# A two-feed-forward attention layer on one core: second feed-forward in two groups, its first tiles placed among the last steps of attention

## The chip, the cores and the metric

One Trainium2 chip, one of its cores. The metric is the device time of one execution in microseconds (us); lower is better. The engines are named as the profile names them: PE is TensorE (matmuls), PEld its weight loads, DVE is VectorE, ACT is ScalarE, POOL is GpSimd, SP the engine that mostly issues DMAs. An engine works through its own instructions in program order; engines wait for each other by semaphores.

## The reference, cut to what matters

```python
# x: (4, 512, 128) f32; 8 experts, hidden 512; 16 heads of 8
x = x + 0.5 * ffn(layernorm(x))      # first feed-forward
x = x + attn(layernorm(x))
x = x + 0.5 * ffn(layernorm(x))      # second feed-forward, same weights

def ffn(x):
    expert_id = argmax(x @ wr + br)                  # one expert for each token
    h = gelu(x @ w1[e] + b1[e]);  y = h @ w2[e] + b2[e]
    return y of the token's own expert

def attn(x):                                         # q, k1, k2, v = x @ W.T, 16 heads
    s1, s2 = q @ k1.T * SCALE, q @ k2.T * SCALE      # both causal
    a = softmax(s1) - sigmoid(lambda) * softmax(s2)
    a = a / max(sum(abs(a)), 1e-6)
    return (a @ v) @ Wo.T
```

## The kernel before, in words

**Feed-forward.** Each is done by expert, not by token. Routing norms a batch's 512 tokens, scores them against 8 experts, forms a one-hot choice (`OH`), ranks each token within its expert (`rank_pe`, `place_dve` to `slotu_dve`, L499 to L557) and scatters the normed rows to a table in HBM, `rows_by_expert`, by four indirect DMAs (`scatter_pool`, L567). `count_pe` counts the tokens of each expert (L599); `table_dve` (L603 to L645, four parts, 17 small VectorE instructions) works out which 128 rows and which expert each tile has; `pad` (L646 to L655) writes 128 padding rows behind each expert's last, eight DMAs at addresses read from memory. Then come tiles: `load_tile` (L666 to L682, one DMA of rows and one of 256 KB of w1), `turn_in_pe` (transpose, L689), `up_pe` (L698), `gelu_act` (L722), `down_pe` (L710), `result_dve` (L739) and `give_back_pool` (indirect DMA to `rows_by_token`, L744). `gather` (L753) fetches the results in order of tokens and `residual_dve` (L759) adds them to X. In a loop over t, PE does up(t), turn_in(t+1), down(t-1). A group of b batches needs 4b + 7 tiles, since no expert shares a tile. The first feed-forward has groups of batch 0 and of batches 1 to 3; the second has one group of all four, 23 tiles.

**Attention.** 16 heads are four quads of four heads for each of 4 batches, so 16 quads (NQ). Everything is laid out in numbered steps g, 11 steps (SLOTS) for a quad and 44 for a batch; `step_pe`, `step_act`, `step_dve`, `step_pool` and `step_sp` say what each engine issues in step g. A quad n passes through three passes: scores for the maxima (steps 11n to 11n+10; DVE maximum at L1258), scores transposed with the maxima subtracted and their exponentials (from 11n+17; PE L974, ACT L1122, sums L1005), and, when the logarithms of coefficients are back, a third pass of six units (`T_AT`, steps 11n+40 to 11n+46: `scaled_pe` L988, `scaled_act` L1131, `cut_scaled_pool` L1403, which sets the entries above the diagonal to zero by an affine select, and `greater_dve` L1285, the maximum of both exponentials), whose sums follow (`usum_pe`, L1018). The first two passes mask the diagonal by small matmuls of a mask (`mask_pe`, L939). The coefficients go as logarithms through PE, ACT and POOL (`log_pool`, L1434 to L1440) and two DMA stages on SP (`log_sp`, L1538 and L1542, step 11n+36). Three pairs of PSUM banks (`pair`) are handed round for scores; a single bank (`single`) serves projections, turns and routing.

**Beside the quads.** The next batch is normed, projected and split in three bf16 parts (`proj_act` L1160 and L1164, `rest`, `middle_act` L1169, `low`; steps 22, 27 and 30 of a batch, and those after). For a finished batch come `OUT_TURN`, `OUT_PROJ` (L1090), the addition to X (ACT copy L1233, POOL L1488), the norm (L433 to L448) and the routing of the second feed-forward (`ROUTE_NORM`, `ROUTE_SCORE`, `ROUTE_RANK`):

```python
T_AT = [40, 41, 42, 44, 45, 46]
USUM_AT = [45, 47, 48, 49]
OUT_TURN = FINISH + STEPS_B - SLOTS + 2                      # 90
OUT_PROJ, ROUTE_NORM, ROUTE_SCORE, ROUTE_RANK = OUT_TURN + 2, OUT_TURN + 9, OUT_TURN + 11, OUT_TURN + 19
STEPS = (BATCH - 1) * STEPS_B + ROUTE_RANK + 8               # 249
```

For the last quad (n = 15) the third pass is in steps 205 to 211; for the last batch add 132 to the offsets. The routing's DVE instructions stand in a step each. After the last step come `second_dve`, `second_pe` and so on: count, table, pads (four on SP, four on ACT), 23 tiles, four gathers, four residuals, four stores. W2 is loaded again by `load_second` (L281 to L285) after the last step of SP.

## Time and profile before

| | |
|---|---|
| device time, median of 3 runs | 687.03 us (681.62 to 698.1) |
| the profiled execution | 681.51 us |
| its span | 679.4 us |
| busy: PE, DVE, ACT, POOL | 539.5, 411.4, 366.2, 267.8 us |
| mean granted clock of TensorE | 0.908 |
| HBM read, written | 36.70 MB, 19.70 MB |

The span is from the first to the last instruction that the profile has; all times in the text are on it. A row of a timeline gives start, duration, engine, line, operation, output and input with shapes, how many instructions were merged, and in brackets how long the engine was idle before and whose end let it go on. A duration of merged instructions is from the first start to the last end, or their sum where they are apart. PEclk is the clock that TensorE was granted, in tenths of 2.4 GHz on the page and as a fraction in the windows; 0.50 is 1.2 GHz. Overlapping matmuls make the busy time of PE larger than the work in it.

### The profile page before, as it was taken

The numbers are of one execution on the slowest core, as the hardware profiler recorded it, in microseconds if no ns is written. First come the engines' busy times: TensorE is split into PE (matmuls) and PEld (weight loads), VectorE is DVE, ScalarE is ACT, GpSimd is POOL, SyncE is SP. The second block draws the span as 40 slices with busy tenths as digits, with TensorE's granted clock in tenths as the row PEclk, the third lists the DMA queues.
The fourth block names the chain that finished last, engine by engine and source line by source line (L and its number), as shares of the span: only waits on it lengthen the run. The fifth ranks groups of instructions, "written<-read, shape, count | busy, mean of one in ns | idle before, by whom it ended". The sixth has DMA issues, their size and how long they took to land.

```text
span 679.4 us, 15762 instructions
## 1 busy us (share of the span) xinstructions
PE 539.5 (79%) x5490; PEld 288.3 (42%) x5490; DVE 411.4 (61%) x858; ACT 366.2 (54%) x658; POOL 267.8 (39%) x468
## 2 busy tenths in 40 slices
PE   3457687778999899798999989989989885425991
PEld 3356676622443333343433333433333341215991
DVE  6524143296568789568788767796887365451332
ACT  1213345403876776766657767566577784203551
POOL 6753242301313335334242751450551547431552
PEclk9999799956999999988989979998999995756996
DMA  7947764730420110320100321001010002316764
GB/s 216 178 126 158 172 181 115 240 123 2 131 75 19 37 41 27 109 80 9 40 13 30 101 94 42 25 18 40 23 38 4 6 2 58 115 24 154 218 176 139
DMA packets 54009, 57.69 MB, mean 85 GB/s; under 512 B 8602, under 2 KB 38330, under 8 KB 53932
## 3 DMA queue, kind: packets, MB, share of 16 engines
q1 hardware_dynamic: 47940, 47.81, 25.5%
q0 software_dynamic: 2720, 5.59, 2.8%
q10 hardware_dynamic: 3272, 3.30, 2.5%
q8 instruction: 45, 0.74, 0.4%
q14 instruction: 32, 0.26, 0.1%
HBM read 36.70 MB, written 19.70 MB: 83 GB/s over the span
## 4 chain that ended last, share of the span: by engine, by line
PE 50%; DVE 19%; DMA 8%; ACT 7%; issue 6%; POOL 5%; SPq 4%; ACTq 1%; DVEq 0%; POOLq 0%
DVE NM L1258 9%; PE sums L1005 8%; PE pair L939 7%; PE pair L698 6%; PE pair L710 5%; PE sums L1018 5%; PE pair L958 5%; PE pair L974 5%; DVE arena L1285 4%; ACT arena L1131 3%; ACT arena L1122 3%; DMA rows_by_expert<-arena 2%; DMA arena<-rows_by_expert 2%; POOL arena L1403 2%; PE pair L988 2%
## 5 line engine op out<-in xcount | busy, mean ns | idle before, releaser
L1258 DVE TENSOR_REDUCE NM<-pair 128x2 f32<-128x1024 f32 (+3 forms) x176 | 196.5, 1122 | 84.5 <-PE pair L958 83.6
L1122 ACT ACTIVATE arena<-pair 128x1024 f32<-128x1024 f32 (+1 forms) x160 | 150.6, 943 | 52.2 <-PE pair L974 51.8
L1403 POOL TENSOR_SCALAR_AFFINE_SELECT arena<-arena 128x256 f32<-128x256 f32 (+1 forms) x96 | 69.2, 722 | 185.5 <-ACT arena L1131 185.3
L1285 DVE TENSOR_TENSOR arena<-arena 128x1024 f32<-128x1024 f32 (+1 forms) x96 | 103.6, 1083 | 17.1 <-POOL arena L1403 17.1
L722 ACT ACTIVATE arena<-pair,B1T 128x128 f32<-128x128 f32 x212 | 60.5, 368 | 78.2 <-PE pair L698 67.2
L1131 ACT ACTIVATE arena<-pair 128x1024 f32<-128x1024 f32 (+1 forms) x96 | 84.9, 891 | 21.0 <-PE pair L988 17.6
L1005 PE MATMUL sums<-arena,VE 128*32 128x128 f32 (+3 forms) x1024 | 95.2, 456 | 0.9 <-ACT oT L1185 0.9
L744 POOL DMA_INDIRECT rows_by_token<-arena,home x53 | 51.2, 965 | 92.7 <-DVE arena L739 92.5
L958 PE MATMUL pair<-stack 52*128 52x128 bf16 (+3 forms) x512 | 70.2, 324 | 1.8 <-DMA stack<-stacks 1.8
L974 PE MATMUL pair<-stack 58*128 58x128 bf16 (+3 forms) x512 | 67.3, 311 | 0.0
L710 PE MATMUL pair<-arena 128*128 x424 | 59.2, 284 | 8.3 <-ACT arena L722 3.5
L939 PE MATMUL pair<-maskb,identb 64*64 64x64 bf16 (+2 forms) x704 | 50.0, 222 | 19.4 <-DVE NM L1258 18.3
L698 PE MATMUL pair<-arena 128*128 128x128 f32 x424 | 61.3, 291 | 4.0 <-DVE arena L731 3.0
L698 PEld LDWEIGHTS pair<-arena 128*128 128x128 f32 x424 | 56.4, 206 | 6.8 <-issue 4.7
L710 PEld LDWEIGHTS pair<-arena 128*128 128x128 f32 x424 | 53.2, 197 | 11.3 <-issue 11.3
L939 PEld LDWEIGHTS pair<-maskb,identb 64*64 64x64 bf16 x704 | 25.3, 109 | 76.3 <-issue 34.6
L1018 PE MATMUL sums<-arena,ones 128*32 128x128 f32 (+3 forms) x512 | 53.0, 490 | 5.1 <-DVE arena L1285 4.9
L939 PE MATMUL pair<-maskTb,identb 64*64 64x64 bf16 (+2 forms) x704 | 48.7, 218 | 5.8 <-DVE NM L1258 2.4
L731 DVE COPY arena<-pair 128x128 f32<-128x128 f32 x53 | 15.4, 291 | 53.7 <-PE pair L689 53.6
L939 PEld LDWEIGHTS pair<-maskTb,identb 64*64 64x64 bf16 x704 | 24.7, 106 | 53.5 <-issue 22.6
L739 DVE TENSOR_TENSOR arena<-pair,arena 128x128 f32<-128x128 f32 x53 | 15.4, 291 | 48.2 <-PE pair L710 47.7
L689 PE MATMUL pair<-ident,arena 128*128 128x128 f32 x53 | 15.7, 296 | 31.7 <-DMA arena<-rows_by_expert 20.3
(199 smaller groups left out, 604.0 us busy)
## 6 DMA issues: line engine op xcount, KB each, us to landing
arena<-in_L_ffn_w_dram SPq DMA_DIRECT2D x53, 256.0 KB, 3.2
stack<-stacks SPq DMA_DIRECT2D x94, 96.0 KB
stacks<-parts SPq DMA_DIRECT2D x9, 384.0 KB, 2.6
arena<-rows_by_expert SPq DMA_DIRECT2D x53, 64.5 KB, 2.9
stacks<-parts SPq DMA_DIRECT2D x11, 256.0 KB, 2.9
arena<-rows_by_token SPq DMA_DIRECT2D x7, 256.0 KB, 3.4
stacks<-parts SPq DMA_DIRECT2D x11, 128.0 KB, 2.8
X<-in_L_attn_x_dram SPq DMA_DIRECT2D x4, 256.0 KB, 3.9
```

What stands on the lines that cost most here:

```text
L698: ins = pe.matmul(bank[2 + s][:, c * P:(c + 1) * P], W1[:, s3, c * P:(c + 1) * P], tinT[:, s, :], start=True, stop=True)
L710: ins = pe.matmul(bank[4 + s][:, 0:D], hidT[:, s, c, :], W2[:, bass.ds(e * (FC * D) + c * D, D)], start=c == 0, stop=c == FC - 1)
L939: pe.matmul(o[r, :, r], identb[r, r], mask[r, r].rearrange("p (a c) -> p a c", a=1).to_broadcast([64, n, 64]), start=True, stop=False, ski ...
L958: ins = pe.matmul(o[:, par, m * W:(m + 1) * W], stack[r, sl, 0, h, i * P:(i + 1) * P], stack[r, sl, 1 + st, h, 0:W], start=False, stop=Tru ...
L974: ins = pe.matmul(o[:, par, m * W:(m + 1) * W], stack[r, sl, 1 + st, h, j * P:(j + 1) * P], stack[r, sl, 0, h, j * P:SEQ], start=False, st ...
L1005: ins = pe.matmul(sums[32 * a:32 * (a + 1), j * P:SEQ], VE[:, n % 2, j, a, 16 - 16 * st:48 - 16 * st], exps(st, n)[:, J_AT[j] + a * W:J_AT ...
L1018: ins = pe.matmul(sums[32 * a:32 * (a + 1), j * P:SEQ], ones9[:, n // (NQ - 1), :], exps(0, n)[:, J_AT[j] + a * W:J_AT[j] + (a + 1) * W], ...
L1122: a_.activation(of_pars(st, h, len(items)), o[:, :, 0:len(items) * W], ACT.Exp).then_inc(pair_a, 1)
L1131: a.activation(E2C[:, u % T_SLOTS, 0:2 * cols].rearrange("p (b c) -> p b c", b=2), o[:, :, 0:cols], ACT.Exp).then_inc(pair_a, 1)
L1258: v.tensor_reduce(NM[:, n % 2].rearrange("p (b g i) -> p b g i", b=2, i=BPB)[:, :, at:at + m, w - 1], pair[:, AT_PAIR["s", g] % 3, :, 0:m ...
L1285: v.tensor_tensor(e1, e1, e2c, ALU.max).then_inc(u_d, 1)
L1403: pool.affine_select(out=e, in_=e, compare_op=ALU.is_ge, fill=0.0, base=0, pattern=[[0, m], [1, P]], channel_multiplier=-1).then_inc(cutc_ ...
```

## The change

- The second feed-forward has two groups: batches 0 to 2 (19 tiles) and batch 3 (11 tiles), 30 tiles.
- The 19 tiles of the first group stand inside the steps of attention (`TILES_WITH`): 4 in step 211 (the last unit of the last quad's third pass), 1 in 214 (after the last sums), 2 in 216, 2 in 223 (output projection), 1 each in 228 (scores), 230 (ranks) and 232 (count), and one each in 236 to 242. In a step they stand behind its other work.
- Their table is made in steps 189 to 192 (`TABLE_WITH`); all 8 pads are issued by SP in step 191, then SP waits for the last quad's sums and loads 4 tiles. The last group's table is in 233 to 236, its pads in 234 (SP, 4) and 234 and 235 (ACT, 4).
- W2 is loaded in step 185 of SP, not after the steps.
- Routing is drawn together: 10 steps from `OUT_TURN` to the count, DVE's seven score instructions in one step, its five place instructions in one.
- The addition of attention's output to X is one DVE instruction that reads PSUM (`single`); ACT's copy and POOL's addition are gone.
- Of a projection ACT makes one part only, not the full copy; `rest` is one DVE instruction that reads PSUM for all batches (before: for batch 0), and ACT no longer waits for `low`.
- For quads 14 and 15 (`MASKED_FROM`) the third pass is masked by `mask_pe`, and the affine selects on POOL are gone.
- At the end the three gathers of the first group are issued by ACT after the fourth tile of the last group, their residuals stand among its tiles, and one gather, residual and store remain behind it.

The diff, cut to its core:

```diff
-GROUPS = [[0], [1, 2, 3], [0, 1, 2, 3]]
+GROUPS = [[0], [1, 2, 3], [0, 1, 2], [3]]
+MASKED_FROM = NQ - 2
-OUT_PROJ, ROUTE_NORM, ROUTE_SCORE, ROUTE_RANK = OUT_TURN + 2, OUT_TURN + 9, OUT_TURN + 11, OUT_TURN + 19
-STEPS = (BATCH - 1) * STEPS_B + ROUTE_RANK + 8
+OUT_PROJ, ROUTE_NORM, ROUTE_SCORE, ROUTE_RANK = OUT_TURN + 1, OUT_TURN + 5, OUT_TURN + 6, OUT_TURN + 8
+ROUTE_COUNT = ROUTE_RANK + 2
+LAST_STEP, LAST_BATCH = (NQ - 1) * SLOTS, (BATCH - 1) * STEPS_B
+TILES_WITH = {LAST_STEP + T_AT[-1]: 4, LAST_STEP + USUM_AT[-1]: 1, LAST_STEP + USUM_AT[-1] + 2: 2, LAST_BATCH + OUT_PROJ: 2,
+              LAST_BATCH + ROUTE_SCORE: 1, LAST_BATCH + ROUTE_RANK: 1, LAST_BATCH + ROUTE_COUNT: 1,
+              **{LAST_BATCH + ROUTE_COUNT + 4 + k: 1 for k in range(7)}}
+TILES_END = max(TILES_WITH) + 1
+STEPS = TILES_END + 1
+TABLE_WITH = {LAST_BATCH - STEPS_B + ROUTE_COUNT + k: part for part, k in enumerate((1, 2, 3, 4))}
+PADS_WITH = LAST_BATCH - STEPS_B + ROUTE_COUNT + 3
+TABLE_LAST = {LAST_BATCH + ROUTE_COUNT + k: part for part, k in enumerate((1, 2, 3, 4))}
+PADS_LAST = LAST_BATCH + ROUTE_COUNT + 2
...
 def scaled_pe(pe, n, k):
+                if n >= MASKED_FROM:
+                    for par in range(2):
+                        mask_pe(pe, o[:, par, ...], maskTb, len(hs))
...
 def usums_at(g):   # new: the last quad's four sums all in the last sums' step
+                if g == LAST_STEP + USUM_AT[-1]:
+                    return [(NQ - 1, j) for j in range(BPB)]
...
 def step_pe(pe, g):
+                for t in tiles_at(g):
+                    if t == SECOND_A[0]:
+                        pe.wait_ge(maxed, NQ * SLOTS)
+                        pe.wait_ge(pair_a, len(TAKEN))
+                        turn_in_pe(pe, t)
+                    if t in SECOND_A:
+                        up_pe(pe, t)
+                    if t + 1 in SECOND_A:
+                        turn_in_pe(pe, t + 1)
+                    if t == SECOND_A[0] + 1:
+                        pe.wait_ge(w2_in, 16 * 2)
+                    if t - 1 in SECOND_A:
+                        down_pe(pe, t - 1)
...
 def proj_act(a, b, t):
-                if b >= 1:
-                    a.wait_ge(low_p, 3 * b + t)
-                first = a.mul(parts_of(b, t)[:, 0, :], o[:], scales[t])
-                if b == 0:
-                    first.then_inc(single_a, 1)
-                else:
-                    a.mul(full_of(b, t)[:], o[:], scales[t]).then_inc(single_a, 1)
+                a.mul(parts_of(b, t)[:, 0, :], o[:], scales[t]).then_inc(part_a, 1)
...
 def step_act(a, g):
+                if g == LAST_STEP + T_AT[-1]:
+                    a.preload_act_table_set("gelu_and_others")
+                if PADS_LAST <= g < PADS_LAST + 2:
+                    pad(a, 3, [2 * (g - PADS_LAST) + e for e in range(4, 6)])
+                for t in tiles_at(g):
+                    if t in SECOND_A:
+                        gelu_act(a, t)
...
 def step_dve(v, g):
+                    xb = X[:, b * BPB:(b + 1) * BPB, :]
+                    v.tensor_tensor(xb, xb, single[:].rearrange("p (j d) -> p j d", d=D), ALU.add).then_inc(single_a, 1)
...
+                for t in tiles_at(g):
+                    if t == SECOND_A[0]:
+                        v.wait_ge(b2_in, 16 * 2)
+                        turned_in_dve(v, t)
+                    if t + 1 in SECOND_A:
+                        turned_in_dve(v, t + 1)
+                    if t - 1 in SECOND_A:
+                        result_dve(v, t - 1)
+            def rest(v, b, t):
+                v.wait_ge(part_a, 3 * b + t + 1)
+                if b >= 1:
+                    v.wait_ge(low_p, 3 * b + t)
+                v.scalar_tensor_tensor(out=full_of(b, t)[:], in0=single[:], scalar=scales[t], in1=parts_of(b, t)[:, 0, :],
+                                       op0=ALU.mult, op1=ALU.subtract).then_inc(single_a, 1)
...
 def step_pool(pool, g):
-                if scaled_at(g):
+                if scaled_at(g) and scaled_at(g)[0] < MASKED_FROM:
                     cut_scaled_pool(pool, *scaled_at(g))
-                b = batch_at(g, ROUTE_RANK + 5)
+                b = batch_at(g, ROUTE_RANK + 2)
                 if b is not None:
                     done(pool, "rT", b)
                     routing.number_pool(pool, b)
                     routing.scatter_pool(pool, b, 1)
...
 def step_sp(sp, g):
+                if g == LAST_STEP + 20:
+                    sp.wait_ge(sums_p, NQ - 1)
+                    load_second(sp)
+                if g == PADS_WITH:
+                    pad(sp, 2, range(E))
+                    sp.wait_ge(sums_p, NQ)
+                    for t in SECOND_A[:TIN_SLOTS]:
+                        load_tile(sp, t, routing)
+                for t in tiles_at(g):
+                    if t + TIN_SLOTS in SECOND_A:
+                        load_tile(sp, t + TIN_SLOTS, routing)
+                if g == PADS_LAST:
+                    pad(sp, 3, range(E // 2))
...
 def second_act(a):
-            pad(a, 2, range(1, E, 2))
             for t in FFN2:
                 gelu_act(a, t)
+                if t == FFN2[3]:
+                    given_back(a, 2)
+                    for b in GROUPS[2]:
+                        gather(a, 2, b)
```

## Rows read from the trace of the kernel before

**Rows 1.** The page: busy time of each engine, and the granted clock in 40 slices.

```profile
PE 539.5 (79%) x5490; PEld 288.3 (42%) x5490; DVE 411.4 (61%) x858; ACT 366.2 (54%) x658; POOL 267.8 (39%) x468
...
PEclk9999799956999999988989979998999995756996
```

**Rows 2.** Windows: length, PE, PEld, DVE, ACT, POOL busy, clock, DMA share, GB/s.

```profile
300.00:400.00 100.00, 91.03 (x1011) 36.06 (x1005) 75.27 (x120) 67.72 (x98) 40.69 (x73) 0.94 0.15 46
560.00:580.00 20.00, 10.74 (x72) 2.46 (x70) 11.80 (x22) 8.91 (x14) 15.57 (x22) 0.55 0.32 88
580.00:600.00 20.00, 7.68 (x54) 3.98 (x47) 7.32 (x24) 2.94 (x5) 6.90 (x11) 0.67 0.18 59
600.00:620.00 20.00, 4.69 (x24) 3.79 (x23) 6.72 (x31) 0.96 (x3) 4.34 (x5) 0.50 0.32 72
640.00:660.00 20.00, 20.00 (x182) 20.00 (x181) 6.73 (x31) 11.73 (x42) 9.89 (x11) 1.00 0.75 206
```

**Rows 3.** Timeline of the expert tiles: TensorE at their start and in mid-run.

```profile
618.79 2.08 PE L698 MATMUL pair<-arena 128*128 128x128 f32 x8 [0.90 <-DMA arena<-in_L_ffn_w_dram]
...
627.62 0.61 PE L710 MATMUL pair<-arena 128*128 x4
...
655.05 1.06 PE L698 MATMUL pair<-arena 128*128 128x128 f32 x8
...
656.95 1.06 PE L698 MATMUL pair<-arena 128*128 128x128 f32 x8
```

**Rows 4.** Timeline, 570 to 585 us: the last quad's logarithms, third pass and sums.

```profile
570.14 0.31 SPq L1538 DMA_DIRECT2D logarithms<-lT  x1
...
573.43 1.36 PE L988 MATMUL pair<-stack 61*128 61x512 bf16 x6 [1.94 <-DMA stack<-logarithms]
...
574.14 4.26 ACT L1131 ACTIVATE arena<-pair 128x1024 f32<-128x1024 f32 x5 [4.02 <-PE pair L988]
...
575.59 4.94 POOL L1403 TENSOR_SCALAR_AFFINE_SELECT arena<-arena 128x256 f32<-128x256 f32 x5
...
584.46 0.58 ACT L1185 COPY oT<-sums 128x512 f32<-128x512 f32 x1 [2.48 <-PE sums L1018]
```

**Rows 5.** Timeline, 593 to 606 us: output, norm and ranks of the last batch.

```profile
593.55 0.58 ACT L1233 COPY obT<-single 128x512 f32<-128x512 f32 x1 [2.23 <-PE single L1090]
...
595.50 0.87 DVE L433 BATCH_NORM_STATS2 stats<-X 128x6 f32<-128x128 f32 x4 [7.28 <-POOL X L1488]
...
604.99 0.19 PE L531 MATMUL single<-seen,onesb 128*128 128x32 bf16 x1 [1.67 <-issue]
```

**Rows 6.** SP's queue in the timeline, and the landing pads in the chain.

```profile
607.64 4.68 SPq L654 DMA_DIRECT2D rows_by_expert<-rows_by_expert  x4
...
612.10 2.63 DMA rows_by_expert<-rows_by_expert
...
615.57 0.38 SPq L679 DMA_DIRECT2D arena<-rows_by_expert  x1
...
621.23 0.33 SPq L682 DMA_DIRECT2D arena<-in_L_ffn_w_dram  x1
```

**Rows 7.** Timeline of the end: last down-projection, gathers, last residuals.

```profile
665.23 1.15 PE L710 MATMUL pair<-arena 128*128 x8 [0.64 <-DVE arena L739]
...
669.84 2.04 SPq L753 DMA_DIRECT2D arena<-rows_by_token  x4
...
675.01 1.48 DVE L759 SCALAR_TENSOR_TENSOR X<-arena,X 128x512 f32<-128x512 f32 x2 [0.75 <-DMA arena<-rows_by_token]
```

**Rows 8.** Timeline inside attention: a scatter, a projection, and 553 to 556 us.

```profile
381.40 1.12 POOL L567 DMA_INDIRECT rows_by_expert<-xn_r,slotu  x1 [0.29 <-POOL xn_r L561]
...
392.49 0.60 ACT L1160 ACTIVATE parts<-single 128x512 bf16<-128x512 f32 x1 [2.02 <-POOL parts L1386]
...
553.82 0.69 DVE L1285 TENSOR_TENSOR arena<-arena 128x512 f32<-128x512 f32 x1 [1.13 <-POOL arena L1403]
...
555.20 0.55 SPq L1542 DMA_DIRECT2D stack<-logarithms  x2
```

More of the change, by code:

```diff
@@ L487, in copy_of @@
             def copy_of(self, b):
-                return self.part(b) if self.first < BATCH else 1
+                return self.copies[self.part(b)]
             def start_dve(self, v):
@@ L593, in build, with count_pe @@
         x_d = sem("ffn_x")
-        def count_pe(pe, routing, k):
+        def count_pe(pe, routing, k, o):
             last = GROUPS[k][-1]
             pe.wait_ge(routing.seen, last + 2)
-            pe.matmul(bank[7][:, 256:256 + E], onesb[:], seen[:, routing.part(last), :], start=True, stop=True).then_inc(count_p, 1)
+            return pe.matmul(o, onesb[:], seen[:, routing.part(last), :], start=True, stop=True)
         TABLE_AT = (0, 2, 7, 12)
@@ L620, in table_dve @@
             tiles = slice(FIRST[k], FIRST[k] + m)
+            if part == 0 and k < 2:
+                v.wait_ge(count_p, k + 1)
             if part == 0:
-                v.wait_ge(count_p, k + 1)
-                step(v.tensor_copy(cnt[:], bank[7][:, 256:256 + E]))
+                step(v.tensor_copy(cnt[:], cnt_sb[:] if k >= 2 else bank[7][:, 256:256 + E]))
                 step(v.tensor_copy(cnti[:, k, :], cnt[:]))
@@ L806, in batch_at, with counted_at, usums_at, tiles_at @@
                 return b if r == 0 and first <= b < BATCH else None
+            def counted_at(g):
+                return {LAST_BATCH - STEPS_B + ROUTE_COUNT: 2, LAST_BATCH + ROUTE_COUNT: 3}.get(g)
+            def usums_at(g):
+                if g == LAST_STEP + USUM_AT[-1]:
+                    return [(NQ - 1, j) for j in range(BPB)]
+                return [(quad_at(g, USUM_AT[j], NQ - 1), j) for j in range(BPB) if quad_at(g, USUM_AT[j], NQ - 1) is not None]
+            def tiles_at(g):
+                first = FIRST[2] + sum(n for at, n in TILES_WITH.items() if at < g)
+                return range(first, first + TILES_WITH.get(g, int(g == TILES_END)))
+            SECOND_A = range(FIRST[2], FIRST[3])
             def scores_at(g):
@@ L1048, in step_pe @@
                     scores_pe(pe, g)
-                for j in range(BPB):
-                    n = quad_at(g, USUM_AT[j])
-                    if n is not None:
-                        usum_pe(pe, n, j)
+                for n, j in usums_at(g):
+                    usum_pe(pe, n, j)
                 n = quad_at(g, TURN_MAX)
@@ L1325, in step_dve @@
                     norm.dve_apply(v, b, 0)
[L1326 to L1328 removed]
+                for t in range(3):
+                    b = batch_at(g + STEPS_B, NEXT_PROJ[t] + 1, 1)
+                    if b is not None:
+                        rest(v, b, t)
+                b = batch_at(g, OUT_PROJ + 1)
+                if b is not None:
+                    done(v, "out", b)
+                    xb = X[:, b * BPB:(b + 1) * BPB, :]
+                    v.tensor_tensor(xb, xb, single[:].rearrange("p (j d) -> p j d", d=D), ALU.add).then_inc(single_a, 1)
+                b = batch_at(g, OUT_PROJ + 1)
+                if b is not None:
+                    taken(v, "out", b)
                     routing.norm.dve_stats(v, b, 1)
[L1330 removed]
+                b = batch_at(g, OUT_PROJ + 3)
                 if b is not None:
@@ L1807, in second_dve @@
         def second_dve(v):
-            for part in range(4):
-                table_dve(v, 2, part)
-            v.wait_ge(b2_in, 16 * 2)
             turned_in_dve(v, FFN2[0])
```

141 lines of the change are left out of this document (63 added, 78 removed).

## The prediction

> **What bounds the kernel now.** I read the page's busy shares and clock line first [rows 1]: TensorE is busy 79% of the span, the others 39 to 61%, and the granted clock is low only near the start and in slices 33 to 36, which is 560 to 620 us. The windows then split the span [rows 2]. From 300 to 400 us TensorE is busy 91 of 100 us, so in the middle of attention it is the bound, and what other engines gain there is worth little. From 560 to 620 us it is busy 10.7 + 7.7 + 4.7 = 23.1 of 60 us, at a clock of 0.50 to 0.67 (mostly the 1.2 GHz level). From 640 us on it is busy all the time at 1.00. So three things end the kernel: TensorE until about 560, a serial chain of 60 us through all engines, then 23 expert tiles.
>
> A tile costs 1.90 us at the full clock, from one up-projection to the next (655.05 to 656.95) [rows 3]. At 1.2 GHz the eight up-projection matmuls take 2.08 us where they take 1.06 at 2.4, so such a tile costs about 3.9.
>
> The chain, in the order of the timeline: the logarithms of the last quad leave SP's queue at 570.1, its third pass starts on TensorE at 573.4 and its sums are copied at 584.5 [rows 4]; output projection, norm and scores follow until the ranks at 605.0 [rows 5]; pads (issued from 607.6), loads (615.6) and the first up-projection (618.8, rows 3) come after [rows 6]; the last down-projection ends at 666.4, the gathers are issued from 669.8 and the end is 679.4 [rows 7].
>
> **The change, part by part.** All sums are against the profiled execution: span 679.4, device time 681.5. The three runs have their median at 687.0, 0.8% above; I forecast on the profiled one's level, since that is where the rows are, and let the range cover the other. A difference of 2% (13.7 us) is about what a measurement of this kernel can tell from no change.
>
> The second feed-forward goes from one group of 23 tiles to groups of 19 and 11, 30 in all. The 7 more cost 7 x 1.90 = 13.3 us of TensorE unless they fall into idle time. Tiles 0 to 9 now stand between the third pass and the ranks, 10 to 18 behind the ranks, and 11 form the last group.
>
> *A, inside attention: -2 us.* ScalarE loses one 0.6 us copy at each of 9 projections, and no longer waits for GpSimd's "low" part there, which cost 2.02 us [rows 8] in each of two batches: at most 9 x 0.6 + 4.0 = 9.4. VectorE takes up a 512-column subtraction at each (0.69, priced by the 128x512 two-input row) and four such additions: 9.0 us in all, where it is busy 75 of 100 and mostly waits for TensorE. Routing steps in one block (seven of 0.2 us) instead of one per step hold up a maximum by about 1 us, a few times. The scatter of four indirect DMAs, each 1.12 us and some 0.3 of issue [rows 8], moves ahead of the last triangle cut of a quad and delays it by 5; after the last scores step this is plain delay (C). Bounds -8 and +3; near -2, since TensorE is the bound here.
>
> *B, the last quad's logarithms wait in SP's queue: +5 us.* SP now issues all 8 pads for the first group at step 191, then waits for them and loads 4 tiles, and only at step 201 sends the logarithms. It is free after the previous quad's logarithms at 555.8 [rows 8]. Four pads took 4.68 us of its queue, 1.38 apart, so eight take 10.2: 566.0. They land 2.63 later [rows 6], 568.7; then four tile loads take what they took before, from 614.8 to 621.6, 6.8: 575.5. The logarithms were issued at 570.1, so +5.4. Even without the queue they would be later than before: the scatter holds the cut that VectorE waited for at 553.8 [rows 8] until 559, and TensorE, ScalarE's copy and the coefficients follow it by 3. Masking by TensorE frees GpSimd for the logarithms and gives back 2 to 4. Bounds 0 and +7; I take 5. Queued behind: the third pass, and with it everything.
> On this the Trainium skill says the opposite (DMA: Bandwidth & Descriptors, "Issuing engines are not separate DMA queues"): spreading issues over engines saves only sequencer time, usually small beside the DMA. By that, pads on one queue would cost nothing and B would be near 0. In the rows the sequencer's 4.68 us exceed the 2.63 of landing, so I go by the rows.
>
> *C, third pass with four tiles: +7.5.* Masks by TensorE (4 small matmuls per unit) take GpSimd's 4.94 us of cuts [rows 4] out of the chain, one step per unit; ScalarE's exponentials, 4.26 + 0.6 for six units, then set the pace, and end 6.0 after the start. Then tiles 0 to 3 run before TensorE, ScalarE and VectorE go on. In the old profile this block takes 618.8 to 628.7 plus the first turn, 10.8 [rows 3], starting at the low clock; the clock may rise earlier here, I take 9.7. VectorE's last two maxima stand behind the third result, and the four sums end 2.8 later. 6.0 + 9.7 + 2.8 = 18.5, where it took 584.4 - 573.4 = 11.0 [rows 4]: +7.5. Bounds +5 (full clock) and +10.
>
> *D, from the sums to the ranks: +15.* This took 584.4 to 605.0, 20.6 us [rows 4, 5]. The direct addition by VectorE saves 1.95 - 0.7 = 1.3 [rows 5]. Tile 4 stands ahead of ScalarE's copy: +2.3. Tiles 5 and 6 end in VectorE results that stand ahead of the finishing steps: +4.0. Tiles 7 and 8 stand ahead of the residual addition: VectorE waits until the down-projection of tile 7: 4.0 at the full clock, 7.1 if TensorE is again at 1.2 GHz. Tile 9 stands ahead of the scores: 2.2 or 4.5. Sum 11.2 to 16.6. The gaps in which VectorE and GpSimd finish and norm stay as long as before, and there the clock was low; I take 15. Bounds 10 and 17.
> The Trainium skill (TensorE: Matmul & The Clock Gate, "Part 1: The HAM clock gate") has the clock start low and activity lift it. With more work in the gaps that would argue for the full clock and D of 11; it carries part of the first rival's chance.
>
> *E, from the ranks to the last down-projection: -12.5.* Before, 605.0 to 666.4 = 61.4 [rows 5, 7], 13.8 of them without tiles. Now 20 tiles stand here, 38 us, with loads of the last group hidden behind them. But ScalarE issues 4 pads itself ahead of the activation of tile 12, and SP the other 4 (again 4.68 and more): ScalarE is free 11.4 after the ranks and the down-projection of tile 12 starts at 12.5; 17 more tiles (32.3), its own 1.1, the unoverlapped last one (0.7) and the 3 gathers that ScalarE issues between activations (0.8), with 1.5 for a low clock after the stall: 48.9. So -12.5. Bounds -17 (pads cost nothing) and -11.
>
> *F, the end: -3.* One gather and one store are left after the last tile where there were four of each (the four gathers took 2.04 to issue, and the last residuals began 5.2 after the first issue) [rows 7]. Bounds -3.5 and -1.
>
> The load of W2 moves up to 540 us, in no one's way: DMA is nearly idle there. Sum: -2 + 5 + 7.5 + 15 - 12.5 - 3 = +10: span 689.4, device time **691.5 us**, 1.5% slower, inside what can't be told from no change.
>
> **Rivals.** *First, faster: the idle TensorE swallows the tiles.* 37 of the 60 us from 560 to 620 are idle [rows 2]; if tiles hold the clock at 2.4 GHz and the queues keep up, every term is at its low end: A -8, B 0, C +5, D +10, E -17, F -3.5 = -13.5, 668.0, which is at the edge of 2%; with the first four tiles half hidden it would be 663. For it: the idle time is real and larger than 13.3. Against it: tiles 0 to 9 stand in program order between links of the chain on the same in-order engines, so they lengthen it instead of lying beside it.
> *Second, slower by more than 2%: the queues and the low clock.* SP's issue (B) and ScalarE's pads (E) at their high ends and all ten early tiles at 1.2 GHz: A +3, B +7, C +10, D +17, E -11, F -2 = +24, 705.5. It decides from the point where the third pass starts later than 5 us after its old distance from the last scores and the clock in that stretch stays under 0.7.
> *Third: attention itself pays.* If VectorE's 9 us of new work and the scatter all land on the maxima, A is +8 instead of -2 and the time 701.5. Against it: its waits for TensorE.
>
> **Chances.** The forecast with what lies around it (within 2%) 0.50; slower by over 2% (second and third rival) 0.33; faster by over 2% 0.17. The range that leaves out 2 in 10 goes from 675 to 706.
>
> **What would show it.** Right: SP's pads at about 556 to 566 and the logarithms of the last quad behind four tile loads; no cuts by GpSimd in the last two quads; the third pass about 5 us later; from its start to the last ranks 50 to 56 us (31.6 before); ScalarE's pads ahead of tile 12; 48 to 50 us from ranks to the last down-projection; 10 instead of 13 after it. Wrong: a clock near 1.00 throughout the stretch, tiles overlapping the finishing and norm steps, or a shift of more than 5 us before 540 us.

## The result, and the profile after

The changed kernel takes 711.76 us (median of 4 runs, 709.17 to 713.21), the one before 690.93 beside it (4 runs, 681.62 to 698.1): a ratio of 1.0397, interval 1.0307 to 1.0487. The ratio is of fast runs alone, and of the four of the kernel before these are 681.62 and 687.03, so it is larger than that of the medians, 1.030. The kernel is slower, where I had forecast 691.5, 1.5% above the profiled run, and a range that ended at 706. Measured again on another chip, the ratio was the same (1.0397, 1.0292 to 1.0502).

The page of the changed kernel, engine busy times and the granted clock [rows 1]:

```profile
PE 563.8 (79%) x5658; PEld 312.6 (44%) x5658; DVE 427.0 (60%) x909; ACT 368.7 (52%) x675; POOL 251.9 (35%) x451
...
PEclk9999899857999999999899899999999965967898
```

Its windows, columns as in [rows 2]; then the stretch from the third pass to the ranks, first in the kernel before, then in the changed one:

```profile
560.00:580.00 20.00, 11.52 (x137) 4.96 (x137) 10.86 (x29) 8.42 (x13) 8.14 (x13) 0.86 0.21 48
580.00:600.00 20.00, 11.38 (x83) 6.27 (x76) 5.87 (x10) 7.44 (x12) 1.48 (x4) 0.50 0.26 76
600.00:620.00 20.00, 15.04 (x132) 12.61 (x131) 7.23 (x28) 7.93 (x26) 7.73 (x10) 0.93 0.44 125
620.00:640.00 20.00, 11.92 (x59) 11.01 (x60) 4.34 (x19) 3.57 (x11) 4.21 (x7) 0.67 0.15 40
```

```profile
573.43:604.99 31.56, 13.69 (x77) 6.84 (x78) 12.20 (x33) 7.97 (x12) 13.19 (x18) 0.61 0.30 90
```

```profile
588.81:645.00 56.19, 39.16 (x264) 32.23 (x265) 18.13 (x65) 19.89 (x52) 12.49 (x17) 0.73 0.25 70
```

The fixed windows hold different work in the two kernels; the stretch from the third pass to the ranks holds the same chain, with ten tiles (0 to 9) in it. TensorE is busy 39.2 us of it where it was busy 13.7, 25.5 more, and the stretch is 24.6 longer. Its idle time was 31.6 - 13.7 = 17.9 and is 56.2 - 39.2 = 17.0. So the tiles filled next to none of the idle time; they made the stretch longer by all they took.

Timeline of the changed kernel, last quad to last ranks [rows 4, 5, 6, 8]:

```profile
564.39 9.87 SPq L673 DMA_DIRECT2D rows_by_expert<-rows_by_expert  x8
...
565.32 0.96 POOL L585 DMA_INDIRECT rows_by_expert<-xn_r,slotu  x1 [0.30 <-issue]
566.29 0.65 POOL L1467 TENSOR_SCALAR_AFFINE_SELECT arena<-arena 128x512 f32<-128x512 f32 x1
...
567.04 0.84 DVE L1342 TENSOR_TENSOR arena<-arena 128x512 f32<-128x512 f32 x1 [5.92 <-POOL arena L1467]
...
577.88 0.38 SPq L698 DMA_DIRECT2D arena<-rows_by_expert  x1
...
583.97 0.42 SPq L1597 DMA_DIRECT2D logarithms<-lT  x1
...
588.81 0.32 PE L973 MATMUL pair<-maskTb,identb 64*64 64x64 bf16 x4 [5.31 <-DMA stack<-logarithms]
...
610.75 0.60 ACT L1230 COPY oT<-sums 128x512 f32<-128x512 f32 x1
...
645.00 0.18 PE L549 MATMUL single<-seen,onesb 128*128 128x32 bf16 x1 [1.77 <-issue]
```

Eight pads hold SP's queue for 9.87 us, the four tile loads start 3.6 later, and the logarithms (ready: their cast ended at 582.4) leave at 583.97. On the other side the scatter stands ahead of the cut, and VectorE has been idle 5.92 us when it comes. The third pass starts at 588.8 (573.4 before), its sums are copied at 610.75 (584.46) and the ranks come at 645.00 (604.99).

To tell the change from the chip it ran on, I take both kernels on one chip (experiments after_again and before_same_chip). Spans are 715.7 and 690.7:

| stretch | before | after | difference | forecast |
|---|---|---|---|---|
| start to the first quad's logarithms | 200.66 | 203.21 | +2.6 | 0 |
| A: to those of quad 13 | 343.19 | 342.03 | -1.2 | -2 |
| B: quad 13 to 14, 14 to 15, and to the third pass | 20.13 + 16.34 + 3.32 | 22.98 + 22.52 + 4.77 | +10.5 | +5 |
| C: third pass to the copy of the sums | 10.99 | 21.15 | +10.2 | +7.5 |
| D: sums to the last ranks | 20.52 | 34.29 | +13.8 | +15 |
| E: ranks to the end of the last down-projection | 62.25 | 54.78 | -7.5 | -12.5 |
| F: the end | 13.30 | 9.97 | -3.3 | -3 |
| sum | | | +25.0 | +10 |

The first pair of profiles (spans 679.4 and 711.0) gives +31.6: its start differs by 6.0 instead of 2.6 and E by -5.4 instead of -7.5; the others agree within 1. The size of A is not resolved by such pairs: the kernel before has 337.1, 338.1 and 343.2 us there in its three profiles. The profile on this chip is also the slowest of its ten runs (692.75, median 687.72); by the medians the two kernels are 29.1 us apart there.

### The profile page after: what moved, and what is told of

Same layout as the page of the kernel before. It is cut to its first block, busy times and chain, and to the rows that moved or that the text cites. A ratio compares the mean times of both kernels' runs of the same rounds, so it can differ in the third digit from the quotient of the medians.

```text
span 711.0 us, 16465 instructions
## 1 busy us (share of the span) xinstructions
PE 563.8 (79%) x5658; PEld 312.6 (44%) x5658; DVE 427.0 (60%) x909; ACT 368.7 (52%) x675; POOL 251.9 (35%) x451
## 4 chain that ended last, share of the span: by engine, by line
PE 52%; DVE 17%; DMA 7%; issue 7%; ACT 6%; POOL 5%; SPq 4%; ACTq 1%; DVEq 0%; POOLq 0%
DVE NM L1312 8%; PE sums L1043 8%; PE pair L717 7%; PE pair L729 7%; PE pair L973 7%; PE pair L992 5%; PE pair L1008 5%; PE sums L1056 4%; DVE arena L1342 3%; DMA rows_by_expert<-arena 2%; PE pair L1025 2%; ACT arena L1182 2%; PE single L1067 2%; ACT arena L1173 2%; DMA arena<-rows_by_expert 1%
## 5 line engine op out<-in xcount | busy, mean ns | idle before, releaser
L1467 POOL TENSOR_SCALAR_AFFINE_SELECT arena<-arena 128x256 f32<-128x256 f32 (+1 forms) x84 | 59.1, 704 | 194.1 <-ACT arena L1182 194.1
L741 ACT ACTIVATE arena<-pair,B1T 128x128 f32<-128x128 f32 x240 | 68.5, 368 | 110.6 <-PE pair L717 100.8
L763 POOL DMA_INDIRECT rows_by_token<-arena,home x60 | 58.5, 975 | 140.7 <-DVE arena L758 139.4
L729 PE MATMUL pair<-arena 128*128 x480 | 71.4, 296 | 13.7 <-ACT arena L741 8.4
L717 PE MATMUL pair<-arena 128*128 128x128 f32 x480 | 72.8, 300 | 8.0 <-DVE arena L750 7.9
L729 PEld LDWEIGHTS pair<-arena 128*128 128x128 f32 x480 | 65.0, 210 | 17.3 <-issue 17.2
L717 PEld LDWEIGHTS pair<-arena 128*128 128x128 f32 x480 | 66.4, 213 | 11.6 <-issue 11.5
L973 PE MATMUL pair<-maskTb,identb 64*64 64x64 bf16 (+2 forms) x752 | 52.4, 219 | 9.1 <-DMA stack<-logarithms 5.3
L1056 PE MATMUL sums<-arena,ones 128*32 128x128 f32 (+3 forms) x512 | 49.6, 464 | 8.0 <-DVE arena L1342 8.0
L758 DVE TENSOR_TENSOR arena<-pair,arena 128x128 f32<-128x128 f32 x60 | 17.5, 291 | 63.5 <-PE pair L729 62.5
L1025 PE MATMUL pair<-stack 61*128 61x512 bf16 (+3 forms) x256 | 35.8, 319 | 2.5 <-ACT arena L1182 2.5
(198 smaller groups left out, 580.7 us busy)
```

Of the source, the lines that this page charges most:

```text
L717: ins = pe.matmul(bank[2 + s][:, c * P:(c + 1) * P], W1[:, s3, c * P:(c + 1) * P], tinT[:, s, :], start=True, stop=True)
L729: ins = pe.matmul(bank[4 + s][:, 0:D], hidT[:, s, c, :], W2[:, bass.ds(e * (FC * D) + c * D, D)], start=c == 0, stop=c == FC - 1)
L741: ins = a.activation(hidT[:, s, c, :], bank[2 + s][:, c * P:(c + 1) * P], ACT.Gelu, bias=B1T[:, bass.ds(e * FC + c, 1)])
L973: pe.matmul(o[r, :, r], identb[r, r], mask[r, r].rearrange("p (a c) -> p a c", a=1).to_broadcast([64, n, 64]), start=True, stop=False, ski ...
L1056: ins = pe.matmul(sums[32 * a:32 * (a + 1), j * P:SEQ], ones9[:, n // (NQ - 1), :], exps(0, n)[:, J_AT[j] + a * W:J_AT[j] + (a + 1) * W], ...
```

## The experiments

All ratios are to the kernel before on the same chip, with 95% intervals. The stretches are those of the table. Experiments 1 to 4 ran on another chip than the changed kernel (711.76), and their intervals overlap with its own or touch it; so a difference to it of a few us between medians says little, and the stretches of the traces decide.

**1. Tile loads behind the logarithms** (term B, SP's queue)

```diff
                 if g == PADS_WITH:
                     pad(sp, 2, range(E))
+                if g == LAST_STEP + TURN_LOG + 1:
                     sp.wait_ge(sums_p, NQ)
                     for t in SECOND_A[:TIN_SLOTS]:
                         load_tile(sp, t, routing)
```

> One move in the changed kernel: SP loads the first 4 tiles one step after the last quad's logarithms (step 202) and not ahead of them. In its trace the logarithms were ready at 582.1 (ScalarE's copy) and left SP at 584.0, and took 4.8 us to reach TensorE where 3.3 were usual. Theory (SP's queue is half of the delay of the last quad, the other half is the scatter ahead of the last cut): 3 to 4 us less than the changed kernel, about 708; the logarithms leave SP within 0.3 us of the copy. Rival (the queue is all of it): 8 to 10 us less, 702. Rival (contention, not order): no change, 711.8.

Measured: 709.48 us, 1.0286 (1.0199 to 1.0374). SP's queue in this kernel:

```profile
566.38 9.89 SPq L673 DMA_DIRECT2D rows_by_expert<-rows_by_expert  x8
584.32 0.33 SPq L1597 DMA_DIRECT2D logarithms<-lT  x1
585.72 0.56 SPq L1601 DMA_DIRECT2D stack<-logarithms  x2
587.51 0.38 SPq L698 DMA_DIRECT2D arena<-rows_by_expert  x1
```

The queue stands empty for 8 us before the logarithms, and yet they come 20.96 after those of quad 14 instead of 22.60: something else holds them nearly as long. The move also gives the hop behind them, 3.19 instead of 4.84 to the third pass. Together 3.3 us, as the theory had it (the medians are 2.3 apart).

**2. The scatter behind the last cut** (term B, GpSimd's queue): `ROUTE_RANK + 2` becomes `ROUTE_RANK + 3` in `step_pool`.

> One move in the changed kernel: GpSimd's scatter for a finished batch is one step later, so behind the last cut of the quad. Theory: VectorE's wait of 5.9 us for that cut at 567 goes, but the time doesn't fall by more than 1 us, since SP still issues 8 pads, waits for them and loads 4 tiles before the last quad's logarithms; they leave SP at the same 584 on the trace's clock. Rival (the scatter is the whole delay): 5 to 6 us less, 706.

Measured: 713.01 us, 1.0309 (1.0219 to 1.0399): no gain clear of the noise, and B's stretches are 1.0 shorter together (48.35 for 49.38), within what the theory allowed. In its timeline SP is now what holds: the cast of the logarithms ends at 580.7 and they leave 5.8 us later.

```profile
580.48 0.26 ACT L1256 CAST lT<-single 48x128 bf16<-48x128 f32 x1 [2.11 <-PE single L1101]
...
586.12 0.33 SPq L701 DMA_DIRECT2D arena<-in_L_ffn_w_dram  x1
586.50 0.42 SPq L1597 DMA_DIRECT2D logarithms<-lT  x1
589.47 0.59 SPq L1601 DMA_DIRECT2D stack<-logarithms  x2
```

From the store of the logarithms to their read pass 2.97 us with four tile loads just ahead, 1.40 in experiment 1 with nothing ahead.

**3. Both moves together**

> Both moves together: loads behind the logarithms, scatter behind the last cut. Theory (two delays side by side, each hiding the other): 8 to 10 us less than the changed kernel, 702 to 704, more than the sum of the two alone (3 to 4 and at most 1). Rival (they add up): about 707.

Measured: 705.62 us, 1.0223 (1.0138 to 1.0308), 6.1 under the changed kernel, where the two alone gave 2.3 and -1.2. That is less than the 8 to 10 of the theory and near the 707 of the rival. The stretches tell the two apart: B is 7.4 us shorter (41.99 for 49.38), where the two moves alone gave 3.3 and 1.0.

```profile
566.52 9.89 SPq L673 DMA_DIRECT2D rows_by_expert<-rows_by_expert  x8
579.19 0.33 SPq L1597 DMA_DIRECT2D logarithms<-lT  x1
580.59 0.57 SPq L1601 DMA_DIRECT2D stack<-logarithms  x2
```

From quad 14's logarithms to 15's are 15.76 us, as before (16.33). With SP's queue alone in the way they were 21.49 (experiment 2), with the scatter alone 20.96 (experiment 1). So two queues each held the logarithms by 5 to 6 us, side by side, and either hid most of the other's removal. The pads themselves cost nothing here: they end at 576.4, before the logarithms are ready.

**4. The tiles behind the ranks** (terms C and D)

```diff
-TILES_WITH = {LAST_STEP + T_AT[-1]: 4, LAST_STEP + USUM_AT[-1]: 1, LAST_STEP + USUM_AT[-1] + 2: 2, LAST_BATCH + OUT_PROJ: 2,
-              LAST_BATCH + ROUTE_SCORE: 1, LAST_BATCH + ROUTE_RANK: 1, LAST_BATCH + ROUTE_COUNT: 1,
+TILES_WITH = {LAST_BATCH + ROUTE_RANK: 1, LAST_BATCH + ROUTE_COUNT: 11,
```

> The changed kernel with the 10 tiles that stood in steps 211 to 228 moved behind the ranks (one tile with step 230, eleven with 232); nothing else. Theory (tiles 0 to 9 lengthen the serial chain one for one, several of them at 1.2 GHz, so that a tile costs 2.5 us there and 1.9 behind): the stretch from the third pass to the ranks goes from 56 to about 31 us, the stretch behind gets 10 x 1.9 = 19 us longer, the pads then stand behind 11 more tiles and the last seven cover less of them; together 3 to 6 us less, 706 to 709. Rival (the early tiles are hidden in idle time, as the change means it): 15 us or more longer, 727.

Measured: 706.44 us, 1.023 (1.0152 to 1.0307), 5.3 under the changed kernel, in the range of the theory.

```profile
593.51 0.32 PE L972 MATMUL pair<-maskTb,identb 64*64 64x64 bf16 x4 [5.57 <-DMA stack<-logarithms]
...
602.38 0.58 ACT L1229 COPY oT<-sums 128x512 f32<-128x512 f32 x1 [1.86 <-PE sums L1055]
...
621.69 0.19 PE L548 MATMUL single<-seen,onesb 128*128 128x32 bf16 x1 [1.67 <-issue]
```

Third pass to ranks is 8.87 + 19.31 = 28.2 us, with the tiles between it was 56.2. Ten tiles cost 2.8 us each there, and behind the ranks the stretch grew from 55.98 to 73.53, 1.75 for each. A tile between the links of the chain costs more than a tile at its own pace, though in the kernel before TensorE was idle 17.9 of the 31.6 us there. The two stretches give 10.5 us together; 5.1 of them are not in this profile's span, since its start is 3.7 later and A 1.4 longer than in the profile of the changed kernel, which the move doesn't touch.

**5. The kernel before again, its direct reads alone, its masks alone, both.** Four kernels on one chip, built from the kernel before. Reads: VectorE's `rest` and the addition to X read PSUM, ScalarE's copies and the waits for `low` are gone. Masks: the third pass of quads 14 and 15 masked by TensorE.

> The kernel before, unchanged, for a second profiled execution. The profiles of the two kernels differ by 6.0 us when the first quad's logarithms leave SP (196.6 and 202.5), ahead of nearly all that was changed. Theory (the one profile of before was a quick execution: its other runs were 687 to 698): this profile leaves there between 197 and 206, ratio 1.00. Rival (the new projection code costs it, since the second batch is projected before that point): again 196 to 198.

> The kernel before with only the changes to projections and output: VectorE reads PSUM for the rest of a projection and for the addition to X, ScalarE's second copy and GpSimd's additions are gone. Theory (term A, with TensorE as the bound in mid-attention): 0 to 3 us less than before, 1.3 of them in the last batch's output. Rival (VectorE's 9 us of new work land on the maxima): 4 us or more slower.

> The kernel before with only the third pass of quads 14 and 15 masked by TensorE. Theory (the cuts were a link of the chain in the tail, 4.9 us of GpSimd's for five units): 2 to 5 us less. Rival (VectorE and ScalarE set the pace there anyway): 0 to 1 us.

> Both of these in the kernel before, with its one group of 23 tiles and its order of the tail. Theory (they lie one behind the other): the sum of both alone, 3 to 7 us less than before, the first version faster than either kernel. Rival: no more than the better of the two.

| | median, us | ratio | interval |
|---|---|---|---|
| before, again | 688.82 | 1.002 | 0.9981 to 1.0059 |
| reads | 681.72 | 0.9941 | 0.99 to 0.9983 |
| masks | 686.22 | 0.9991 | 0.9954 to 1.0029 |
| both | 681.57 | 0.989 | 0.9842 to 0.9938 |

The kernel before left its first logarithms at 197.9 us, where both theories on it meet, so it settled nothing by itself (experiment 6 does more).

The intervals of the kernel with the reads and of the one with both lie wholly below 1, so the gain of about 1% is real if small. Reads: 4.1 us by the ratio, above the 0 to 3 of the theory. Masks: 0.6 by the ratio, as the rival had it, though the interval leaves room for 3. That the two gains add is not shown: the medians of both and of the reads alone are the same (681.57 and 681.72) and their intervals overlap. The kernel with both is the version that I keep, as it is faster than the one before and the changed one. The addition, in the kernel with the reads alone:

```profile
594.87 0.69 DVE L1318 TENSOR_TENSOR X<-X,single 128x512 f32<-128x512 f32 x1 [5.32 <-PE single L1084]
595.59 0.87 DVE L433 BATCH_NORM_STATS2 stats<-X 128x6 f32<-128x128 f32 x4
```

It takes 1.24 us from the sums to the ranks (19.28 against 20.52; I had 1.3). Where the rest of the gain arises is not shown: the middle of attention is 334.6 us against 338.1, but the kernel with the masks alone, whose code is the same as that of before up to there, has 343.3. The first logarithms come 2.4 later (200.27 against 197.89). Six stores of the second batch's parts on SP's queue stretch over 11.75 us instead of 9.31, and in this window (190 to 200 us; the kernel before first, the one with the reads second) the clock is lower; which of the two leads to the delay was not tried:

```profile
190.00:200.00 10.00, 9.38 (x117) 4.50 (x118) 6.82 (x6) 5.79 (x10) 2.34 (x7) 1.00 0.28 86
```

```profile
190.00:200.00 10.00, 10.00 (x88) 4.47 (x88) 5.74 (x5) 4.79 (x9) 2.79 (x9) 0.76 0.25 83
```

The masks shorten the third pass by 1.2 (9.69 against 10.93 to 10.95) and the way from quad 14's logarithms to 15's by 0.5 (16.01 against 16.50).

**6. Both kernels on one chip**

> The changed kernel unchanged, on the same chip as the kernel before. The first logarithm store of SyncE came at 202.54 us in the changed kernel and at 196.57 in the one before, but the kernels built from the changed one and run on another chip had it at 203.2 to 206.3. Theory: the start is later because of the change (its setup is longer and its program is another), so on one chip this kernel has the store 3 to 6 us behind the kernel before, and the ratio stays at 1.03 to 1.04. Rival: the start is a matter of the chip that a program falls on (how fast its transfers land in the first 40 us), so that on one chip both have the store within 1.5 us of each other and the ratio falls to 1.02 to 1.03.

> The kernel before, unchanged, on the same chip as the others of this set, for its profile. Both theories: a ratio within 0.6% of 1. Theory (the start belongs to the change): first logarithm store at 196 to 199 us. Rival (the start belongs to the chip): at a time within 1.5 us of the changed kernel's on this chip.

Measured: after 716.84 us, 1.0397 (1.0292 to 1.0502), before 687.72, 0.9986 (0.9952 to 1.0021). The first logarithms in the kernel before, then in the changed one:

```profile
200.66 0.31 SPq L1538 DMA_DIRECT2D logarithms<-lT  x1
```

```profile
203.21 0.31 SPq L1597 DMA_DIRECT2D logarithms<-lT  x1
```

2.55 apart, between the two theories (3 to 6 and under 1.5). The kernel before has them at 196.6, 197.9 and 200.7 in its three profiles, so one pair of profiles can't size this. Over all profiles the groups do not overlap: the kernel before and the one with the masks alone 196.6 to 200.7 (four), with the direct reads 199.6 to 201.3 (three), with two groups 202.5 to 206.3 (nine). So a later start does belong to the change, 2.6 us or more; the direct reads explain a part, the rest stays open. The ratio did not fall, as the rival had it.

**7. The seam joined** (term E): the seam is the passage from the first group's tiles in the steps to the loop of the last group's. Tile 19 is turned in beside tile 18 and runs up beside its down-projection.

```diff
-                    if t in SECOND_A:
-                        up_pe(pe, t)
-                    if t + 1 in SECOND_A:
-                        turn_in_pe(pe, t + 1)
+                    up_pe(pe, t)
+                    turn_in_pe(pe, t + 1)
...
 def second_pe(pe):
-            turn_in_pe(pe, FFN2[0])
-            for t in list(FFN2) + [FFN2[-1] + 1]:
+            for t in list(FFN2)[1:] + [FFN2[-1] + 1]:
```

(and the same on VectorE)

> The changed kernel, and tile 19 (the first of the last group) is turned in beside tile 18 and runs up beside tile 18's down-projection, instead of behind it. Theory: the seam between the two loops empties the pipeline of tiles once, 4.5 us from up-projection to up-projection where 1.9 is the rule, so the end of the last down-projection comes 2 to 2.7 us earlier and 706 to 710 us are left. Rival: SyncE's loads or GpSimd's give-backs set the pace there, and the time stays within 1 us of the changed kernel's.

Measured: 710.5 us, 1.0324 (1.0257 to 1.0392), and ranks to the last down-projection 52.65 instead of 54.78. The seam in the changed kernel, at which two bubbles of 0.64 and 0.68 stand beside a down-projection and an up-projection that nothing overlaps:

```profile
672.47 1.06 PE L717 MATMUL pair<-arena 128*128 128x128 f32 x8
673.37 1.06 PE L729 MATMUL pair<-arena 128*128 x8
675.07 1.15 PE L729 MATMUL pair<-arena 128*128 x8 [0.64 <-DVE arena L758]
676.06 0.27 PE L708 MATMUL pair<-ident,arena 128*128 128x128 f32 x1
677.01 1.13 PE L717 MATMUL pair<-arena 128*128 128x128 f32 x8 [0.68 <-DVE arena L750]
```

4.54 us from one up-projection to the next, where 1.90 is the rule. In its stretch the theory held, at its low end (2.1 of 2 to 2.7). The medians of the two kernels on this chip are 6.3 apart (716.84 and 710.5); the profiles put 3.5 of that in A, which the edit leaves alone, so only the 2.1 are the seam's.

**8. All repaired:** experiments 3, 4 and 7 in one kernel.

> The changed kernel with the tile loads behind the last quad's logarithms, the scatter behind the last cut, all eleven tiles of the first group from the last ranks on (one with the ranks, ten with the counts and behind them) and the seam joined. Theory: the gains add where they are in different stretches: 6 us (both moves), 5 (tiles behind the ranks) and 2.5 (seam), so 696 to 700 us, 1.01 to 1.02 of the kernel before: even repaired, two groups do not pay, since behind the last ranks as many tiles stand as before and the order of the tail has more steps. Rival: with the third pass and the sums at the pace of before (14 us from the last logarithms to the sums) the tail comes to the level of before or below, 685 to 690 us, because the order of work was all that was wrong.

Measured: 693.22 us, 1.0064 (1.002 to 1.0108): 2.8 below the range of the theory, far from the 685 to 690 of the rival, and still above the kernel before. Third pass to ranks is 27.8 us, less than the 31.5 of before, but ranks to the last down-projection 72.36 against 62.25. In its middle, between tile 11 and tile 15:

```profile
636.46 1.06 PE L716 MATMUL pair<-arena 128*128 128x128 f32 x8
637.46 1.06 PE L728 MATMUL pair<-arena 128*128 x8
641.56 2.05 PE L716 MATMUL pair<-arena 128*128 128x128 f32 x8 [3.04 <-DVE arena L749]
...
645.52 2.07 PE L728 MATMUL pair<-arena 128*128 x8 [1.70 <-ACT arena L740]
647.38 1.92 PE L716 MATMUL pair<-arena 128*128 128x128 f32 x8
...
652.97 1.06 PE L716 MATMUL pair<-arena 128*128 128x128 f32 x8
```

```profile
638.56 4.81 ACTq L672 DMA_DIRECT2D rows_by_expert<-rows_by_expert  x4
```

Four tiles take 652.97 - 636.46 = 16.5 us instead of 7.6, 8.9 more: table parts on VectorE, four pads on ScalarE, and after them the half clock (0.54 from 640 to 650).

**9. The pads between tiles:** in the repaired kernel SP issues one pad beside each of eight tiles, ScalarE none, and the table's parts stand beside every other tile.

```diff
-                if PADS_LAST <= g < PADS_LAST + 2:
-                    pad(a, 3, [2 * (g - PADS_LAST) + e for e in range(4, 6)])
...
-                if g == PADS_LAST:
-                    pad(sp, 3, range(E // 2))
+                if PADS_LAST <= g < PADS_LAST + E:
+                    pad(sp, 3, [g - PADS_LAST])
```

> The repaired kernel, and the eight pads of the last group are issued by SyncE one beside each of eight tiles of the first group instead of four and four in a row on SyncE and ScalarE before tile 12; the four parts of its table stand beside every other tile. Theory: the pads in a row are what is left of the seam between the groups (in the repaired kernel TensorE idled 3.0 us for the turned-in tile 12 at 641.56, then ran four tiles at the half clock to 651): with the row of pads gone, 4 to 7 us go from the stretch between the last ranks and the last down-projection (72.4 before), so 686 to 690 us, level with the kernel before and above the one with the direct reads and masks alone. Rival: the tiles' loads on SyncE fall behind with a pad of 1.2 us between them, and the pace of the tiles goes from 1.9 to 2.5 us for eight tiles: 692 to 697 us.

Measured: 694.98 us, 1.0086 (1.0044 to 1.0128): the rival held. SP's queue in mid-row:

```profile
641.52 0.57 SPq L672 DMA_DIRECT2D rows_by_expert<-rows_by_expert  x1
642.93 0.35 SPq L697 DMA_DIRECT2D arena<-rows_by_expert  x1
643.50 0.33 SPq L700 DMA_DIRECT2D arena<-in_L_ffn_w_dram  x1
644.66 0.56 SPq L672 DMA_DIRECT2D rows_by_expert<-rows_by_expert  x1
```

3.1 us for a pad and a tile's two loads, from one pad to the next, where the tile needs 1.9. The clock stays at 1.00 from 620 on, so the half clock is not the root of it. Ranks to the last down-projection are 74.72 us (72.36 with the pads in a row). Spreading the pads gave nothing: in a row they stop ScalarE, spread they stop the loads.

**10. Reads and masks again**, on the chip of experiment 9.

> The kernel before with the direct reads of PSUM and the masked third pass alone, again, on the same chip as the repaired two-group kernel. Theory: 0.986 to 0.992 of the kernel before, and 1 to 1.5% below the repaired one. Rival: the gain of the first measurement was that chip's, and the ratio is 0.995 to 1.003.

Measured: 681.21 us, 0.9864 (0.98 to 0.9929), 14 us (2%) below the two-group kernel beside it. The gain of the first measurement held; the distance to two groups is larger than the 1 to 1.5% of the theory.

## Why the prediction was wrong

The sign of the forecast and of every term was right; the size was not: +10 forecast, +25.0 on one chip. The 15 us between them are B (5.5), E (5.0), C (2.7), the start (2.6, for which there was no term) and A (0.8), less D and F (1.5). The idea that tiles in program order lengthen the chain, which the forecast rested on, was right; the step that failed is the pricing of what stands in the queues: SP's and GpSimd's ahead of the last logarithms (B), and ScalarE's, VectorE's and the seam's ahead of the last group (E).

**B was the worst (+5, measured +10.5).** Three things failed in it. The queue came out close: quad 14's logarithms to 15's grew by 6.2, for which I had 5.4 from the pads and loads. But I then took the queue alone and set off a gain from the masks of 2 to 4 against the scatter, where experiments 1 to 3 show both holding the logarithms at the same time, and experiment 5 has 0.5 from the masks. That cost the forecast 1.2. The hop from logarithms to third pass grew by 1.5, because their store stands behind four tile loads; I had not priced it. And quad 13's to 14's grew by 2.9, in a stretch where I had looked for nothing: every kernel with routing drawn together has 21.8 to 23.0 there, every one without 20.1 to 21.1, the moves of experiment 3 included. Those kernels also have the load of W2 and the start of the table there, so that the routing does it is not shown; the direct reads and the masks alone leave it as it was (20.1).
On the rule I weighed here (the Trainium skill, DMA: Bandwidth & Descriptors, "Issuing engines are not separate DMA queues"), by which B would be near 0: the trace disagrees. Eight pads took 9.87 us of one queue, and with the four tiles' loads behind them they held logarithms that had been ready for 5.8 us (experiment 2); behind the pads alone nothing was held (experiment 3).

**C (+7.5, measured +10.2).** The pass itself took 5.8 us to the first tile, for which I had 6.0. The four tiles took 11.2 (turn at 594.6 to the end of the last down-projection at 605.85) and not 9.7: the clock was 0.50 until 600. The sums ended 2.7 later, as forecast, but the copy that ends the stretch stands behind tile 4's activation:

```profile
609.73 1.14 ACT L741 ACTIVATE arena<-pair,B1T 128x128 f32<-128x128 f32 x4 [3.61 <-PE pair L717]
610.75 0.60 ACT L1230 COPY oT<-sums 128x512 f32<-128x512 f32 x1
```

Those 2.2 us I had booked under D, so C itself was short by 1.2 at most.

**D (+15, measured +13.8)**: without tile 4's share it is 12.7 forecast, again 1.1 short. C and D together were +22.5 forecast, +23.9 measured, and experiment 4 confirms the step behind both: taken away, the ten tiles give back 28 us there. The clock of the whole stretch was 0.73 for 0.61 before: more work, and not the full clock on which D would have been 11.

**E (-12.5, measured -7.5; the bounds were -17 and -11).** Of the 5 us, 2.1 are the seam, which I had not seen in the diff. The others stand ahead of tile 12 (times of the first profile). I let ScalarE be free 11.4 us after the ranks; its row of pads began 9.85 after them and ended at 14.4, since tiles partly at the half clock stood before it, and the four table parts ahead of the turned-in tile:

```profile
654.60 4.88 SPq L673 DMA_DIRECT2D rows_by_expert<-rows_by_expert  x4
...
654.85 4.56 ACTq L673 DMA_DIRECT2D rows_by_expert<-rows_by_expert  x4
...
658.19 1.13 PE L717 MATMUL pair<-arena 128*128 128x128 f32 x8 [3.21 <-DVE arena L750]
...
660.15 2.20 ACT L741 ACTIVATE arena<-pair,B1T 128x128 f32<-128x128 f32 x8 [7.60 <-PE pair L717]
...
661.55 2.08 PE L729 MATMUL pair<-arena 128*128 x8 [2.12 <-ACT arena L741]
```

The down-projection of tile 12 comes 16.55 after the ranks (15.55 in the profile of the table) and not 12.5. Later the three gathers on ScalarE cost an idle TensorE 1.04 us (0.8 forecast).

**F** was right (-3.3 for -3). **A** (-1.2 for -2, -0.2 in the first pair) lies inside its bounds, but no pair of profiles resolves it. **The start (+2.6)** had no term: I looked for no cost ahead of the first quad. Kernels with the direct reads start later than the kernel before on the same chip (2.4), and two-group kernels later still.

**The rivals.** The first (tiles swallowed by the idle TensorE) fell to its own counter-argument: experiment 4 has 2.8 us for a tile in the idle stretch. The second was nearest, and in part the truth: its first condition held (third pass 10.5 late), its second for one window of three (0.86, 0.50, 0.93), and its sum of +24 is nearly the +25.0 measured. That the sums agree is in part luck: A and D came out 4.2 and 3.2 below its values, B, E and the start 3.5, 3.5 and 2.6 above. The third did not happen.

**The level.** I forecast on the profiled run, 681.5; the runs beside the changed kernel have their median at 690.9. The forecast of 1.5% on that level would have been 701, 11 below the time measured, so most of the miss is the terms'. The measured +25.0 on my level is 706.5, at the edge of the range; the level did the rest.

**Could two groups pay?** The repaired kernel answers it against the one with reads and masks. Behind the ranks the first tile starts after 1.2 us instead of 13.8: -12.6. Against that stand 7 more tiles, 7 x 1.9 = 13.3, and the second set of pads with its table and the low clock behind it, 8.9 (experiment 8): +9.6, and measured is 72.36 - 62.65 or 62.86 = +9.5 to +9.7. The end gives back 3.1 to 3.5. That is 6 us of the 12.0 between the two profiles (692.2 and 680.2, on two chips); of the rest the start has 2.8, quad 13 to 14 1.8, and A 3.2, which is within its scatter, and the last quad gives back 1.7. So no order of the work found here makes the two groups pay; the tail lost is shorter than the price of hiding it.

## What to carry to other kernels

Work put "into idle time" of an in-order engine lies beside a chain only if no link of the chain stands behind it: count it at full price, and at the clock of that stretch, unless it is issued behind the last link. When a step moves, list what stands behind it on every engine's queue, and expect two queues to hold the same thing at once: undoing one of them shows little, so undo both. A split that doubles fixed work (pads, tables, partly filled tiles) has to be charged with all of it first.

## What the runs showed of the hardware

- Eight pads in a row, whose addresses are read from memory, took 9.87 us of a queue (changed kernel); a pad and a tile's two loads took 3.1 us (experiment 9).
- Behind the loads of four tiles (256 KB each, and their rows) on one queue, the read that waits for a small store was issued 2.97 us after the store (experiment 2), and 1.40 with nothing ahead (experiment 1).
- The granted clock was 0.50 from 580 to 600 us and 0.93 from 600 to 620, and fell to 0.67 from 620 to 640, as TensorE's busy time went from 15.0 to 11.9 us of 20. The first two up-projections of the block took 2.05 and 2.04 us, at 1.2 GHz, and only the third 1.06.
- The same program had its first logarithms at 196.6, 197.9 and 200.7 us in three profiles. A difference of 4 us between two single profiles is no effect of a change.
